# A transformer layer on one core: cross-attention with operands stacked by DMA, 32-row score tiles and a division behind a transpose

## The diff under test

The high and low parts of rotated queries and keys go to a scratch in memory and come back as rows of 32 per head (8 high, 8 high, 8 low and so on, one row for the maximum), in one tensor `qk` for both operands. Score tiles are one head each: two products of 31 or 32 rows by 256 columns for the first scores, two for the second, both in strip t % 4 of the array. The weighted values are copied by ScalarE, transposed by TensorE, divided by VectorE, transposed back and multiplied by the output weights in one product. The value bias is folded into the output bias. The second normalisation and the mean square behind it are worked out together by GpSimd from the same statistics, and ScalarE and GpSimd write what VectorE wrote.

```diff
@@ semaphores, all engines: waits that start at 0 are left out instead of raised by a credit of 32
-    return n + 1 + CREDIT - depth
+def wait_free(eng, sem, n, depth):
+    if n >= depth:
+        eng.wait_ge(sem, n + 1 - depth)
...
+    scr = nc.dram_tensor("xscr", (2, P, 6, D), F32, kind="Internal").ap()
-        kmx = sb("kmx", [P, 4, XH, D], F32R)
-        qx = sb("qx", [P, 4, 2, D], F32R)
+        qk = sb("qk", [P, 4, 2, 2, D], F32R)
@@ DMA queue, x_step
-                    for j in range(4):
-                        r = slice(XROW * j, XROW * j + XROW)
-                        sp.dma_start(kmx[r, (k + 2) % 4, j::4, :].bitcast(F32),
-                                     kstage[r, k % 2, :, :].bitcast(F32)).then_inc(x_km[(k + 2) % 4][j // 2], 16)
+                if k % 2 and valid(k, m, 3):
+                    sp.wait_ge(x_lo, done(2 * n + 1))
+                    sp.dma_start(scr[n % 2, :, 0:4], hilo[:, n % 2].bitcast(F32)).then_inc(x_scr, 16)
+                    sp.dma_start(scr[n % 2, :, 4:6], hilo[:, n % 2, 0:4:3].bitcast(F32)).then_inc(x_scr, 16)
+                if valid(k, m, 2):
+                    sp.wait_ge(x_scr, 32 * (b // 2 + 1))
+                    wait_free(sp, x_s2, 8 * b + 7, 32)
+                    rows = scr[(b // 2) % 2, 64 * (b % 2):64 * (b % 2) + 64].rearrange("(g r) f q -> r g (f q)", g=2)
+                    for c, f in enumerate((4, 0, 2)):
+                        sp.dma_start(qk[c::4, s].rearrange("p g w q -> p g (w q)").bitcast(F32),
+                                     rows[:, :, D * f:D * f + 2 * D]).then_inc(x_qk[s], 16)
@@ GpSimd, x_step
+            def norm_factors(n):
+                link(rstd_of(var, 1, r, 1))
+                link(g.tensor_tensor(q, r, r, ALU.mult))
+...
+                g.tensor_tensor(sc, r, q, ALU.mult).then_inc(x_st, 1)
+                    link(g.tensor_copy(hT[:, 0, :, tok], hTf[:]))
+                    g.tensor_tensor(hT[:, 1, :, tok], hTf[:], hT[:, 0, :, tok].bitcast(F32), ALU.subtract).then_inc(x_hlo, 1)
+                    g.tensor_scalar(x_sb[:, n, :], ysum[:, n % 2], xst[:, n % 2, 0:1], xst[:, n % 2, 1:2],
+                                    ALU.mult, ALU.add).then_inc(x_x2, 1)
@@ ScalarE, x_step
-                        a.activation(kstage[:, k % 2], bank[:, 1, :].rearrange("p (g q) -> p g q", g=2),
-                                     ACT.Identity, bias=K("onescol")).then_inc(x_stack[1], 1)
-                        a.copy(qx[:, (k + 2) % 4], bank[:, 0, :].rearrange("p (g q) -> p g q", g=2)).then_inc(x_stack[0], 1)
+                        a.copy(ont[:], bank[:, 1, 0:D]).then_inc(x_onte, 1)
+                        a.copy(pvs[:].rearrange("p g q -> p (g q)"), bank[:, 7, :]).then_inc(x_pvs, 1)
@@ VectorE, x_step
-                        v.transpose(tn[:, s].rearrange("p a b -> p (a b)"), bank[:, 7, :]).then_inc(x_n1, 1)
-                        v.transpose(onx[:, (k - 1) % 4].rearrange("p g q -> p (g q)"),
-                                    tn[:, s].rearrange("p a b -> p (a b)")).then_inc(x_norm, 1)
+                        o = bank[:, 1, :].rearrange("p (h r) -> p h r", r=XROW)
+                        link(v.reciprocal(rs[:], o[:, :, XD]))
+                        v.tensor_tensor(on_x[:, n % 2, :, b, :].rearrange("p c (h d) -> p c h d", d=XD),
+                                        o[:, :, 0:XD].rearrange("p (c h) d -> p c h d", c=2),
+                                        rs[:].rearrange("p (c h o) -> p c h o", c=2, o=1).to_broadcast((P, 2, XH, XD)),
+                                        ALU.mult).then_inc(x_on, 1)
@@ TensorE, x_step
-                        gr, c, hp = t // 4, (t // 2) % 2, t % 2
-                        r = slice(64 * hp, 64 * hp + 64)
-                        mm(bank[:, 3 + t % 2, :], qx[r, s, gr, P * c:P * c + P],
-                           kmx[r, s, 4 * gr + 2 * hp:4 * gr + 2 * hp + 2, :].rearrange("p h k -> p (h k)"),
-                           start=True, stop=True).then_inc(x_s1, 1)
+                        s, gr, j = (m + 1) % 4, t // 4, t % 4
+                        r = slice(XROW * j, XROW * j + MAXROW)
+                        for c in range(2):
+                            last = mm(bank[:, 3 + t % 2, D * c:D * c + D], qk[r, s, gr, 0, P * c:P * c + P], qk[r, s, gr, 1, :],
+                                      start=True, stop=True, skip_group_check=True)
-                        j = S2_HEAD[tb % 4]
-                        r = slice(64 * (j // 2), 64 * (j // 2) + 64)
+                        s, gr, j = mb % 4, tb // 4, (tb + 2) % 4
+                        r = slice(XROW * j, XROW * j + XROW)
                         for c in range(2):
-                            last = mm(bank[:, 5 + t % 2, D * c:D * c + D], kmx[r, s, 4 * gr + j, P * c:P * c + P], qx[r, s, gr, :],
+                            last = mm(bank[:, 5 + t % 2, D * c:D * c + D], qk[r, s, gr, 1, P * c:P * c + P], qk[r, s, gr, 0, :],
                                       start=True, stop=True, skip_group_check=True)
-                        for w in (1, 0):
-                            for gr in range(2):
-                                for part in range(2):
-                                    last = mm(bank[:, w, D * gr:D * gr + D], sel_r[:, ((w * 2 + b) * 2 + gr) * 2 + part, :],
-                                              hilo[:, slot, w, part, :], start=part == 0, stop=part == 1, skip_group_check=True)
+                        mm(bank[:, 1, 0:D], xwo[:], ont[:], start=True, stop=True).then_inc(x_y, 1)
+                        for i in range(4):
+                            c, gr = i // 2, i % 2
+                            last = nc.tensor.transpose(bank[:, 1, P * i:P * i + P], pvs[:, gr, P * c:P * c + P], K("ident"))
+                        for c in range(2):
+                            last = nc.tensor.transpose(bank[:, 1, P * c:P * c + P],
+                                                       on_x[:, n % 2, c].rearrange("p b h -> p (b h)"), K("ident"))
```

More of the change, by code:

```diff
@@ L207, in build @@
         px = sbX("px", [P, 2, 4, 2, D])
[L208 to L213, removed]
+        pvs = sbX("pvs", [P, 2, D])
+        rs = sbX("rs", [P, 16])
+        on_x = sbX("on", [P, 2, 2, 2, C])
+        ont = sbX("ont", [P, D])
         hx = sbX("hx", [P, 2, D])
+        hTf = sbX("hTf", [P, 2, P])
         scopeX.close()
@@ L413, in _ @@
             g.memset(half[:, 2:3], RMS_EPS)
-            g.memset(half[:, 3:4], 1.0 / D)
-            g.memset(kmx[:].bitcast(F32), 0.0).then_inc(zeroed, 1)
+            g.memset(half[:, 3:4], -1.0)
+            g.memset(xwo[:], 0.0).then_inc(xwo_zero, 1)
+            g.memset(qk[:].bitcast(F32), 0.0).then_inc(zeroed, 1)
             link(g.memset(vst[:], 0.0))
             g.memset(vst[:, :, :, :, :, XD:XD + 1], 1.0).then_inc(zeroed, 1)
-            pool.wait_ge(ld_c, 32)
+            pool.wait_ge(ld_c, 16)
             pool.wait_ge(consts_ready, 1)
@@ new lines, in low_part @@
+            def low_part(n, w):
+                pool.wait_ge(x_hi, done(2 * n + w))
+                g.tensor_tensor(hilo[:, n % 2, LOW[w]], roped[:, w], hilo[:, n % 2, HIGH[w]].bitcast(F32),
+                                ALU.subtract).then_inc(x_lo, 1)
+            def norm_factors(n):
+                u = n % 2
+                mean, var = mv[:, u, 0:1], mv[:, u, 1:2]
+                r, nmr, q, sc, bi = (xst[:, u, i:i + 1] for i in range(5))
+                pool.wait_ge(x_var, done(n))
+                wait_free(pool, x_h, n, 2)
+                link(rstd_of(var, 1, r, 1))
+                link(g.tensor_tensor(q, r, r, ALU.mult))
+                link(g.tensor_tensor(nmr, mean, r, ALU.mult))
+                link(g.tensor_tensor(q, q, var, ALU.mult))
+                link(g.tensor_tensor(nmr, nmr, half[:, 3:4], ALU.mult))
+                link(g.tensor_tensor(q, q, half[:, 2:3], ALU.add))
+                link(g.tensor_tensor(q, q, half[:, 0:1], ALU.pow))
+                link(g.tensor_tensor(bi, nmr, q, ALU.mult))
+                g.tensor_tensor(sc, r, q, ALU.mult).then_inc(x_st, 1)
@@ L463, in x_step @@
+            def x_step(m, k):
+                if k % 2 == 0 and valid(k, m, 4):
+                    rotated(pair_of(m, k, 4), 0)
                 if k % 2 == 0 and valid(k, m, -4):
                     n = pair_of(m, k, -4)
-                    pool.wait_ge(x_var, done(n))
-                    rstd_of(mv[:, 0, 1:2], 1, rstd[:, 0:1], 1).then_inc(x_rstd, 1)
-                if k % 2 == 0 and valid(k, m, -4):
-                    n, u = pair_of(m, k, -4), ((k - 4) // 2) % 2
-                    pool.wait_ge(x_sq, done(n))
-                    link(g.tensor_tensor(ms[:, u:u + 1], ms[:, u:u + 1], half[:, 3:4], ALU.mult))
-                    rstd_of(ms[:, u:u + 1], 2, rr[:, u:u + 1], 1).then_inc(x_rr, 1)
+                    pool.wait_ge(x_hte, done(n))
+                    tok = slice(n * P, n * P + P)
+                    link(g.tensor_copy(hT[:, 0, :, tok], hTf[:]))
```

(169 more changed lines are left out.)

319 lines of the change are left out of this document (109 added, 210 removed).

## The program it belongs to

```python
q = split_heads(_proj(x, Wq, bq)); k = split_heads(_proj(c, Wk, bk)); v = split_heads(_proj(c, Wv, bv))
q = _apply_rotary(q_emb, q); k = _apply_rotary(k_emb, k)
scores = jnp.einsum('bhtc,bhsc->bhts', q, k) / math.sqrt(K_CH)
p_attn = jax.nn.softmax(scores, axis=-1)
out = jnp.einsum('bhts,bhsc->bhtc', p_attn, v)
out = out.transpose(0, 1, 3, 2).reshape(b, N_HEADS * K_CH, t_t)
return _proj(out, Wo, bo)
...
x = _layernorm(x + xattn(x, ctx), axis=-1)
h = x * rsqrt(mean(x * x) + eps) * w        # first step of the feed-forward block
```

## Where the time went without the edit

| | before |
|---|---|
| median of 3 runs | 372.98 us (370.75 to 373.19) |
| profiled execution: time, span | 375.23 us, 373.4 us |
| PE busy | 335.7 us (90%) |
| DVE busy | 260.2 us (70%) |
| ACT busy | 176.3 us (47%) |
| POOL busy | 134.8 us (36%) |
| mean granted TensorE clock | 0.951 |

### One profiled run, no edit

How to read it: one execution, slowest core, us unless ns; L and a number is a source line. 1 busy time by engine, 2 the same in 40 slices (tenths; PEclk the granted TensorE clock), 3 DMA queues, 4 the chain that set the end, 5 groups by cost and what they waited for, 6 DMA issues and landing times.

```text
span 373.4 us, 6332 instructions
## 1 busy us (share of the span) xinstructions
PE 335.7 (90%) x2260; PEld 205.6 (55%) x2260; DVE 260.2 (70%) x487; ACT 176.3 (47%) x365; POOL 134.8 (36%) x149
## 2 busy tenths in 40 slices
PE   4996999999768999999999999999977999999990
PEld 1471343335535455555555555554445788888880
DVE  1529899987365487889898989989665436444656
ACT  1121443333223376667676777786628334334320
POOL 2869999992221020212213122201163022222203
PEclk9998999999855699999999999999999999999996
DMA  8910000000110011222222222210000052111003
GB/s 265 370 58 2 0 2 1 2 1 2 28 28 20 11 29 32 73 72 73 54 60 63 74 72 69 68 38 4 1 2 1 4 193 90 58 56 58 1 0 112
DMA packets 14462, 20.00 MB, mean 54 GB/s; under 512 B 2008, under 2 KB 10968, under 8 KB 14304
## 3 DMA queue, kind: packets, MB, share of 16 engines
q1 hardware_dynamic: 14432, 19.61, 17.5%
HBM read 14.20 MB, written 1.08 MB: 41 GB/s over the span
## 4 chain that ended last, share of the span: by engine, by line
PE 64%; DVE 15%; POOL 12%; issue 4%; ACT 2%; DMA 1%; POOLq 0%; DVEq 0%; SPq 0%; ACTq 0%
PE bank L1080 13%; PE bank L987 9%; PE bank L956 8%; POOL a_masked L434 6%; PE bank L1110 6%; PE bank L1040 5%; DVE b_nmax L724 5%; PE bank L871 4%; POOL a_masked L448 4%; PE bank L1000 3%; PE bank L969 3%; DVE b_rope L748 2%; PE bank L1011 2%; PE bank L875 2%; PE bank L926 2%
## 5 line engine op out<-in xcount | busy, mean ns | idle before, releaser
L724 DVE TENSOR_REDUCE b_nmax<-bank 128x2 f32<-128x512 f32 x128 | 85.9, 682 | 27.7 <-PE bank L987 27.6
L553 ACT ACTIVATE x_px<-bank 128x512 f32<-128x512 f32 x128 | 76.0, 596 | 45.3 <-PE bank L1000 43.9
L987 PE MATMUL bank<-b_kmx,b_qx 64*128 64x512 f32 x128 | 65.2, 527 | 5.9 <-DVE b_nmax L724 5.7
L1000 PE MATMUL bank<-b_qx,b_kmx 64*128 64x256 f32 x256 | 64.9, 336 | 0.0
L1080 PE MATMUL bank<-b_hT,b_kmx 128*128 128x512 f32 x216 | 53.2, 396 | 0.0
L987 PEld LDWEIGHTS bank<-b_kmx,b_qx 64*128 64x128 f32 x128 | 24.1, 194 | 45.9 <-issue 32.6
L1080 PEld LDWEIGHTS bank<-b_hT,b_kmx 128*128 128x128 f32 x216 | 39.5, 188 | 8.4 <-DVE b_hT L771 0.4
L956 PE MATMUL bank<-x_px,b_vst 128*32 128x256 f32 x512 | 41.1, 394 | 1.1 <-ACT x_px L553 0.7
L1000 PEld LDWEIGHTS bank<-b_qx,b_kmx 64*128 64x128 f32 x256 | 38.7, 190 | 3.1 <-issue 2.0
L434 POOL TENSOR_TENSOR a_masked<-a_QT,b_con 128x1024 f32<-128x1024 f32 x16 | 37.5, 2365 | 0.4 <-PE bank L926 0.4
L1110 PE MATMUL bank<-b_kmx 128*128 128x256 f32 x216 | 28.7, 283 | 0.6 <-DVE b_kmx L810 0.6
(11 more groups left out here) (123 smaller groups left out, 540.6 us busy)
## 6 DMA issues: line engine op xcount, KB each, us to landing
b_kmx<-b_kstage SPq DMA_DIRECT2D x64, 64.0 KB, 2.0
f_wb<-wrows SPq DMA_DIRECT2D x8, 512.0 KB, 3.7
b_wgu<-in_wgu SPq DMA_DIRECT2D x9, 256.0 KB, 2.7
b_wdn<-in_wdn SPq DMA_DIRECT2D x9, 128.0 KB, 2.7
p_xT<-in_xT SPq DMA_DIRECT2D x2, 512.0 KB, 5.1
p_sel<-in_sel SPq DMA_DIRECT2D x1, 1024.0 KB, 9.4
b_x<-in_x SPq DMA_DIRECT2D x1, 1024.0 KB, 11.7
b_cx<-in_ctx SPq DMA_DIRECT2D x1, 1024.0 KB, 13.9
```

Source lines behind the costliest of these rows:

```text
L553: a.activation(px[:, tb // 4, S2_HEAD[tb % 4]].rearrange("p c q -> p (c q)"), bank[:, 5 + t % 2, :], ACT.Exp, scale=float(XD) ** -0.5).the ...
L724: v.tensor_reduce(nmax[:, (k + 1) % 2, t // 4, (t // 2) % 2, 2 * (t % 2):2 * (t % 2) + 2], bank[:, 3 + t % 2, :].rearrange("p (h k) -> p h ...
L987: mm(bank[:, 3 + t % 2, :], qx[r, s, gr, P * c:P * c + P], kmx[r, s, 4 * gr + 2 * hp:4 * gr + 2 * hp + 2, :].rearrange("p h k -> p (h k)") ...
L1000: last = mm(bank[:, 5 + t % 2, D * c:D * c + D], kmx[r, s, 4 * gr + j, P * c:P * c + P], qx[r, s, gr, :], start=True, stop=True, skip_grou ...
```

## Forecast, written ahead of the run

It took TensorE to bound the cross-attention stage. About 2 us saved over seven pairs against 1 us at the first batch and 1 us at the end nearly cancel: 371 us, no clear change, range 351 to 387 us.

## On the chip

New time over old: 1.171, so slower.

| | before | after |
|---|---|---|
| median | 372.9 us (370.75 to 373.19) | 452.53 us (435.12 to 468.46) |
| profiled execution: time, span | 375.23, 373.4 us | 436.9, 434.3 us |
| mean granted TensorE clock | 0.951 | 0.773 |
| PE / DVE / ACT / POOL busy | 335.7 / 260.2 / 176.3 / 134.8 us | 388.5 / 228.0 / 168.7 / 151.5 us |

The change made the kernel slower by 17%: the ratio is 1.171, 95% interval 1.162 to 1.179. The four executions of the new kernel were 435.12, 436.9, 468.17 and 468.46 us, with mean clocks of 0.780, 0.773, 0.705 and 0.705; the ratio and the profile are those of the first two.

The account below looks back on a forecast made before the run.

Parts of the forecast that it names:

- TensorE sets the pace, so VectorE's relief brings little: Cross-attention stage: TensorE busy 38.97 of 40 us, VectorE 34.70; VectorE loses four full-width transposes per pair but doesn't bind.
- First and second scores, now in one 32-row strip, run one behind the other: Score tiles in cross-attention: estimated 0.65 us a tile, 3.4 us more per pair of batches, of which an estimated 0.8 returns.
- the saving from the removed selection products: TensorE in cross-attention: eight selection products gone, 2.3 us per pair; with fewer value-product groups 2.9 us less per pair.
- the balance: Cross-attention, savings against slower score tiles: about 0.3 us less per pair of batches, 2 us over seven pairs.
- About 1 us more at the entry, 1 us at the end: Longer way through scratch memory delays the first batch by 1 us; last division through ScalarE and TensorE costs about 1 us.
- Seven pairs at full clock: Cross-attention: the per-pair balance of about 0.3 us less was counted over seven pairs at full clock, 2 us.
- way to slower: Strictly serial strips, or late tile maxima or copies, 1.5 us more per pair, and longer half-clock stretch at start: 386 us.
- The sum: Whole kernel: about 2 us saved over seven pairs against 1 us at the first batch and 1 us at the end; 371 us.

## Looking back

### Why the prediction was wrong

It forecast 371 us, no clear change, with a range of 351 to 387 us; the kernel took 452.53 us.

- *TensorE sets the pace, so VectorE's relief brings little.* Right: VectorE's busy time fell from 260.2 to 228.0 us and the stage's pace at full clock didn't change.
- *First and second scores, now in one 32-row strip, run one behind the other: 0.65 instead of 0.44 us a tile, which eats the saving from the removed selection products.* Right for the tile, 0.67 us in the trace, and for the balance: a pair of batches takes 19.77 us at full clock, where it took 19.74 us. But that the balance came out was partly luck, for neither side of it showed at its size. With the second scores moved to another strip the tile went back to 0.43 us and the pair to 18.47 us: the order cost 1.30 us a pair there, not 2.6 (3.4 less 0.8), and what was removed had saved 1.27 us, not 2.9, while TensorE then waits for VectorE a part of the time.
- *About 1 us more at the entry, 1 us at the end.* Not what decided. The first rise of the clock came at 142 instead of 128 us, which costs about 5 us.
- *Seven pairs at full clock.* This is the step that failed. The sum took the clock of the stage before as given and asked only what each product costs at that clock. The new stage doesn't keep it: in the profiled execution the clock fell from 2.4 to 1.2 GHz at about 193 us, in the midst of work that had run at full clock for 50 us, and stayed there to the stage's end. A pair then takes 31.58 instead of 19.77 us, which over 136 us is an estimated 51 of the 62 us lost between the two profiled executions. The prediction's way to slower named a longer stretch at half clock, but only at the start, and priced it, with more, at 386 us.
- *The sum.* The terms as given, 2 us saved and 1 and 1 us added, lead from 373 back to 373 us; for the 371 us it gives no further term.

The main cause is that half-clock stretch, and what brings it about in this kernel is that the first and second scores of a tile lie in the same 32-row strip of the array. The run that shows it changed one index: with the second scores in another strip, so that two products work side by side, the kernel took 381.39 us with a mean clock of 0.90, against 436.9 us and 0.773 in the profiled execution of the changed kernel, and from 148 us to the stage's last values at 267 us it left the full clock only for a dip of some 3 us.

Why one strip at a time costs the clock is argued and not shown. That too few rows of the array are at work fits the first two of these runs; the third shows what isn't enough:

- With the score products on all 128 rows the clock stayed at 2.4 GHz and the kernel took 364.54 us.
- With 64 rows, and the tile as long as with 32 (0.66 us), it kept 2.4 GHz from 152 us on and took 394.72 us with a mean clock of 0.92.
- Eight useless products per step on 128 rows, the size of the removed selection products, didn't hold the clock: 455.42 us, mean clock 0.778 to 0.824. So the loss of the selection products alone doesn't explain the fall.

But in the first two TensorE also stood idle less, 0.93 of 40 us with 128 rows and 0.56 with 64, where the changed kernel had 2.34 us ahead of its fall, and all exponentials were close to one. No run changed the rows alone, and none took the pauses out and left the strips as they were. Nor does the account by rows cover the kernel of before with both scores in the same half: 64 rows at a time and the selection products on 128, and yet over 120 us at half clock.

Waiting alone is not the cause: the kernel with two strips at work had TensorE busy for 8.59 of 10 us at full clock, with longer pauses than the changed kernel, while the kernel of before with both scores in the same half had it busy for 10.00 of 10 us at half clock. The Trainium skill, page "TensorE: Matmul & The Clock Gate", Part 1 on the clock gate, says that the clock is set by how busy the engine has lately been; the two stretches just named differ from that, if busy is the share of time that the profile shows, and here the measurement decides. But a pause may be what sets off a fall where one strip works at a time: in the changed kernel TensorE was idle for 0.40 us, waiting for a copy by ScalarE, until 191.60 us, and the clock fell at 193 us. All seven falls of the clock that the traces hold between the stage's first rise and its last values (one here, five with the useless products on 128 rows, one with two strips) come shortly behind such a pause, of 0.40 to 0.97 us. Many pauses of that length were followed by none, so it can't be the whole account.

Left open: what quantity the chip measures; whether the rows, the pauses or both together bring the clock down, and whether the values of the exponentials have a part in it; why it held for 50 us in the changed kernel and fell behind the third pause of its kind and not the first; and why the kernel of before with both scores in one half took between 395.91 and 453.6 us, with no change of work where its clock rose.

### What to carry to other kernels

Before a product is cut to fewer rows of the array, ask what the cut does to TensorE's clock, and price the stage at 1.2 GHz as the way it can end badly. Row strips pay where products in different strips are issued next to each other: one index put them there and took 56 us off the changed kernel's profiled time. If the pace at equal clock is unchanged and the time is not, read the clock's strip before any wait. And a wait in the chain need not be idle time of the engine: read from its own instructions whether it had other work meanwhile, before a run is said to have kept the wait.

### What the runs showed of the hardware

- Products in different row strips overlap, those in the same strip do not: 0.43 against 0.67 us for the four products of a tile. The Trainium skill, page "TensorE: Matmul & The Clock Gate", Part 3 on packing small matmuls, says that products in distinct row groups run concurrently; the traces agree.
- A product's time doesn't depend on its rows: two products of 256 columns take 0.24 us with 32, 64 and 128 rows where no change of the array's shape lies ahead of them. Behind such a change they take 0.43 us, about 0.19 us more: on 64 rows the first scores at 166.31 us follow another kind of product, those at 168.64 us follow scores.
- The granted clock can differ for the same work: in one execution a stage ran at 1.2 GHz for over 120 us with TensorE busy all the time, then at 2.4 GHz to its end.
